# Four self-attention stages: turned banks before weighing, and two identity products ahead of each wait

### What does this kernel compute?

```python
# layer 1, over the context: keys and values are [context, x]
attn = jnp.einsum('bhnd,bhmd->bhnm', q * scale, k)
attn = jax.nn.softmax(attn, axis=-1)
out = jnp.einsum('bhnm,bhmd->bhnd', attn, v) ; out @ w_proj.T + b_proj
# layer 1 feed-forward block and layer 3: causal
scores = jnp.where(mask, -jnp.inf, q @ k.T)
attn = jax.nn.softmax(scores / np.sqrt(HEAD_DIM), axis=-1)
# layer 2: a bias by distance
probs = jax.nn.softmax(scores + bias[None], axis=-1)
```

### What does the change do?

In every unit TensorE now turns the odd bank before it weighs the earlier unit, not after. Two identity products (`stream`), until now only in the stage with distances, are issued in all four stages ahead of the wait for the even bank's scaling. The output product moves ahead of the odd bank's turning in the stage over the context (there with the turning of x) and in the stage with distances; in the causal stages it stays behind the scores. VectorE takes the context rows (`take_context`) behind the second inversion, not ahead of the first.

```diff
@@ turn_probs
                 else:
                     pe.wait_ge(pT_even.sem, pT_even.done(g))
-                if alibi and i == 0:
+                if i == 0:
                     stream(pe, core, t_ps[:, 0, :], 2)
                 pe.wait_ge(scaled.sem, scaled.done(2 * g + i))
@@ unit of TensorE
+                    ends_one = u == OUT and begun_out(b, first)
+                    if ends_one and (alibi or kt == 2):
+                        out(b - BEHIND, j if BEHIND == 2 else 1 - j, *out_after(b, left))
+                    if kt == 2 and u == NP - 1 and left == 2:
+                        turn(b + 2, j)
+                    if u > 0 or not first:
+                        turn_probs(turned[0], turned[2], 1)
                     if u > 1 or not first:
                         weigh(*weighing)
-                    if u > 0 or not first:
-                        turn_probs(turned[0], turned[2], 1)
-                    if alibi and u == OUT and begun_out(b, first):
-                        out(b - BEHIND, j if BEHIND == 2 else 1 - j, *out_after(b, left))
                     if u < NP - 1:
                         score(b, j, u + 1)
                     elif left:
                         score(b + 1, 1 - j, 0)
-                    if not alibi and u == OUT and begun_out(b, first):
-                        out(b - BEHIND, j if BEHIND == 2 else 1 - j, *out_after(b, left))
-                    if u == NP - 1 and left == 2:
+                    if ends_one and not alibi and kt == 1:
+                        out(b - BEHIND, j, *out_after(b, left))
+                    if kt == 1 and u == NP - 1 and left == 2:
                         turn(b + 2, j)
@@ unit of VectorE
-                    if u < 2 and not first:
-                        take_context(b - 1, 1 - j, u)
                     invert(b, u, 0)
                     if u > 0 or not first:
                         copy_probs(*((b, u - 1) if u else (b - 1, NP - 1)))
                     invert(b, u, 1)
+                    if u < 2 and not first:
+                        take_context(b - 1, 1 - j, u)
```

### Where does the old version spend its time?

How to read it: one execution, slowest core, us unless ns; L and a number is a source line. 1 busy time by engine, 2 the same in 40 slices (tenths; PEclk the granted TensorE clock), 3 DMA queues, 4 the chain that set the end, 5 groups by cost and what they waited for, 6 DMA issues and landing times.

```text
span 3023.3 us, 73372 instructions
## 1 busy us (share of the span) xinstructions
PE 2703.8 (89%) x26317; PEld 2221.8 (73%) x26317; DVE 1684.5 (56%) x3627; ACT 1414.9 (47%) x4543; POOL 1434.3 (47%) x1645
## 2 busy tenths in 40 slices
PE   7898998569989989969987989999996996999999
PEld 6777777446666657659985867787875995768888
DVE  7999999654456655564436753333333224555633
ACT  4666656434456657742227852223232335763210
POOL 3777777633367665543335652323322334663320
PEclk9999999779999989969998999999995997999999
DMA  3000000100000000141111020000016111010100
GB/s 100 3 2 2 2 2 2 56 30 1 24 16 14 17 20 1 56 143 46 48 65 51 0 96 12 7 10 10 7 33 243 36 34 52 0 49 29 53 10 20
DMA packets 75153, 106.26 MB, mean 35 GB/s; under 512 B 11024, under 2 KB 54672, under 8 KB 74656
## 3 DMA queue, kind: packets, MB, share of 16 engines
q1 hardware_dynamic: 68960, 86.68, 8.7%
q0 software_dynamic: 5952, 16.26, 1.7%
HBM read 88.50 MB, written 14.42 MB: 34 GB/s over the span
## 4 chain that ended last, share of the span: by engine, by line
PE 62%; DVE 6%; POOL 5%; issue 4%; ACT 3%; DMA 1%; SPq 1%; DVEq 0%; ACTq 0%; POOLq 0%
PE e_out_ps L2532 5%; PE up_ps L2512 4%; PE t_ps L683 4%; PE turn_ps L2512 4%; PE s_ps L667 4%; PE bank_a L1579 3%; PE bank_b L1579 3%; PE bank_d L720 2%; PE bank_a L629 2%; PE frame_ps L1658 2%; POOL probs L584 2%; PE bank_b L1595 2%; PE bank_d L637 2%; PE bank_a L1595 2%; ACT probs L817 2%
## 5 line engine op out<-in xcount | busy, mean ns | idle before, releaser
L584 POOL TENSOR_TENSOR probs<-probs,inv 128x512 f32<-128x512 f32 x320 | 328.1, 1040 | 262.6 <-DVE inv L942 262.2
L3473 POOL TENSOR_TENSOR hc<-h,bc 128x1024 f32<-128x1024 f32 x128 | 302.0, 2360 | 112.5 <-DVE h L3754 85.3
L817 ACT ACTIVATE probs<-s_ps,negmax 128x128 f32<-128x128 f32 (+1 forms) x768 | 297.6, 414 | 8.3 <-DVE negmax L902 6.3
L3754 DVE TENSOR_TENSOR_SCAN h<-da,dbu_ps 128x1024 f32<-128x1024 f32 x128 | 292.5, 2286 | 11.2 <-DVE dbu_ps L3766 4.6
L683 PE MATMUL t_ps<-ident,probs 128*128 128x128 f32 x1280 | 207.8, 286 | 39.6 <-POOL probs L584 31.2
L683 PEld LDWEIGHTS t_ps<-ident,probs 128*128 128x128 f32 x1280 | 140.8, 142 | 101.5 <-POOL probs L584 38.3
L3701 ACT ACTIVATE da<-dta_ps 128x1016 f32<-128x1016 f32 x128 | 130.3, 1018 | 149.0 <-PE dta_ps L3563 148.7
L3563 PE MATMUL dta_ps<-dt,a_spread 32*128 32x128 f32 x2048 | 153.2, 289 | 43.6 <-ACT da L3701 20.8
L902 DVE TENSOR_REDUCE negmax<-s_ps 128x4 f32<-128x1024 f32 (+1 forms) x128 | 156.6, 1224 | 46.0 <-PE s_ps L667 44.7
L2437 POOL DMA_INDIRECT rows<-expert_rows_in,row_from x62 | 80.8, 1303 | 211.4 <-PE x_ps L2505 195.1
L3563 PEld LDWEIGHTS dta_ps<-dt,a_spread 32*128 32x128 f32 x2048 | 128.7, 191 | 67.0 <-ACT da L3701 30.6
(11 more groups left out here) (512 smaller groups left out, 6889.2 us busy)
## 6 DMA issues: line engine op xcount, KB each, us to landing
cT<-in_ctx_turned SPq DMA_DIRECT2D x32, 256.0 KB, 2.6
w_down<-in_L_ffn_w SPq DMA_DIRECT2D x8, 1024.0 KB, 11.8
w_up<-in_L_ffn_w SPq DMA_DIRECT2D x8, 1024.0 KB, 13.0
c_in<-in_ctx SPq DMA_DIRECT2D x16, 256.0 KB, 2.7
w_gate<-in_L_ffn_w SPq DMA_DIRECT2D x8, 512.0 KB, 7.0
w_up<-in_L_ffn_w SPq DMA_DIRECT2D x8, 512.0 KB, 8.8
w_down<-in_L_ffn_w SPq DMA_DIRECT2D x8, 512.0 KB, 8.8
w_gate<-expert_rows_out SPq DMA_DIRECT2D x8, 512.0 KB, 6.5
```

Source lines behind the costliest of these rows:

```text
L584: pool.tensor_tensor(probs[:, u % 2, i], probs[:, u % 2, i], inv[:, u % 2, HB * i:HB * (i + 1)].unsqueeze(2).broadcast_to([P, HB, W]), ALU ...
L817: last = act.activation(probs[:, u % 2, i, k, :], src, ACT.Exp, bias=negmax[:, u % 2, at], accum_out=sums[:, u % 2, at])
L3473: pool.tensor_tensor(hc[:, s % 4], h[:, s % 2], bc[:, j, 1, :].unsqueeze(1).broadcast_to([P, 2 * G, P]), ALU.mult).then_inc(hc_ready.sem, 1)
L3754: dve.tensor_tensor_scan(flat(h[:, s % 2]), flat(da[:, s % 4]), dbu_ps[s % 2][:, :, :, :].rearrange("p i g t -> p (i g t)"), 0.0, ALU.mult ...
```

### How long did it take before?

| | |
|---|---|
| time, median of 3 | 3023.95 us (3023.87 to 3025.72) |
| the profiled execution | 3025.05 us, span 3023.3 us |
| PE busy over the span | 2703.8 us (89%) |
| DVE, ACT, POOL busy | 1684.5, 1414.9, 1434.3 us |
| mean granted clock of PE | 0.946 of full speed |

### What was predicted before the run?

TensorE's fixed order was taken to set the pace, with short waits on VectorE and GpSimd. 3024 + 6 + 12 + 11 came near 3053, lowered to 3046 us for overlap and clock; range 3018 to 3062 us.

### Faster or slower?

Run time went up by 0.76%.

| | before | after |
|---|---|---|
| time, median | 3023.91 us (3021.53 to 3025.72, 4 runs) | 3046.41 us (3041.27 to 3048.61, 4 runs) |
| ratio to before, 95% interval | | 1.0076 (1.0064 to 1.0088) |
| span of the profiled execution | 3023.3 us | 3046.8 us |

The change costs 0.76%. The page of the kernel after shows the added work, and the waits that went and came. The first line here is of its part on busy time, the second of its part on groups (busy, mean ns | idle time before, and what ended most of it).

A forecast was written before the change was run, and what follows sets the result against it.

The forecast's parts named there:

- waits for VectorE's copy of the keys: Stage with distances: output product right after the key projection idles TensorE about 1 us an item, +12 us in sum.
- In the other units the identity products fill a wait for GpSimd, at no cost: Stage over the context: added identity products are hidden in the units other than the later ones, costing nothing.
- the loss of 11 us: Stage over the context: later copy of the values and later scores cost +11 us over 16 items.
- The chain by way of the copy of the values: Over the context: later weighing delays VectorE's values copy, then inversion, GpSimd's scaling and next turning; about 0.4 us an item.
- the 0.4 us forecast: Over the context: about 0.4 us an item lost where VectorE's copy of the values waits for the weighing.
- the 0.3 us set down for later scores: Over the context, later units: output product and weighing ahead push the scores back, perhaps 0.3 us an item.
- 0.1 us a unit, +6 us: Causal stages: identity products mostly fall into waits; 0.1 us a unit stays open over 64 units, about +6 us.
- The forecast's way to the faster side: Earlier odd bank, freed inversion, unbroken weighing save 0.1 us in 160 units, products hidden: 3008 us; chance of faster 0.18.
- a steadier clock: First causal stage: a steadier clock may give some time back; no separate size given.
- the 7 us taken off: Whole kernel: from near 3053 to 3046 us, for terms overlapping existing waits and a possibly steadier clock.

The follow-up runs named there:

- order alone: Changed kernel without the added identity products and, in the stage with distances, with the output product behind the weighing: 3019.46 us, ratio to the kernel before 0.9991.

### Why was the prediction right in its sum and wrong in its shares?

**The main cause.** The kernel became 22.5 us slower (3023.91 to 3046.41 us). With the two added identity products taken out again it took 3028.73 us, 17.7 us less; with only the output product of the stage with distances put behind the weighing, 3036.32 us, 10.1 us less; with both, 3019.46 us, the time of the kernel before within its interval (0.9982 to 1.0001). So the loss is the identity products, for about two thirds, nearly all of it in the stage over the context (258.42 us between its first and last output product with them, 240.83 us without), and the early output product in the stage with distances, for about one third. The new order of turning and weighing by itself costs nothing that can be measured.

**The stage with distances: right in mechanism, near in size.** The forecast was that the output product, now straight behind the key projection, waits for VectorE's copy of the keys for about 1 us an item, +12 us in all. The eleven waits read were 0.97 us each and the stage took 10.6 us more between its first output product and its last (151.36 to 161.98 us). With the output product behind the weighing the item fell from 11.63 to 10.96 us.

**The stage over the context: the sum near, the reason wrong.** The step that failed is "In the other units the identity products fill a wait for GpSimd, at no cost"; the loss of 11 us was put down to the order, by way of VectorE's copy of the values and the later scores. The runs showed the reverse. The order alone leaves the item at 16.55 us (16.56 before); between the stage's output products it is worth +0.7 us, and the products +17.6 us. The products take 0.55 us four times an item, 2.2 us. The waits that they could fill in the kernel before were 0.16 us, one too short to be listed, 0.35 us and none, some 0.6 us an item, so "at no cost" did not follow from that trace. Their share that is not covered is 1.25 us an item with the new order (16.55 to 17.80) and 0.92 us with the old one (16.56 to 17.48).

The chain by way of the copy of the values is real: with the new order and no added products, the turning behind it waited 0.74 us for GpSimd, not 0.35 us, and the unit of the value projection, one of the item's four, took 4.53 us, not 4.09 us, about the 0.4 us forecast. The unit that turns x became longer, too, by 0.22 us, not far from the 0.3 us set down for later scores. But the unit of the query and key projections and that of the output product became shorter by 0.28 and 0.37 us, which the forecast did not look at. With the products added as well, the unit of the value projection is the only one where they are free (4.53 to 4.49 us); the others pay 0.48, 0.51 and 0.30 us. The new order makes the products dearer by 0.3 us an item, and why stays open. In the changed kernel an odd bank's turning waits 0.55 us for ScalarE's copy, but with the products taken out it waits as long (11 such waits, 6.0 us), so the products do not bring that wait. The identity products of one unit wait 0.21 us for VectorE's copy, which they do not with the old order; that this is part of the 0.3 us was not shown. The term was +11 us; measured between the output products, it was +18.3 us.

**The causal stages: mis-sized.** 0.1 us a unit, +6 us, were allowed for the products. Measured: -1.2 and +1.2 us. The mechanism was right, and there was more to fill than was allowed for: in the last causal stage of the kernel before, weight loads waited 0.51 us ahead of the value projection and 0.35 us ahead of the query projection in each item, and with the products added to that kernel, 0.45 us from their start to that of the turning behind them, twice an item, neither wait is listed any more and the item took 11.30 in place of 11.23 us. In that stage the new order gives 0.09 us an item (11.23 to 11.14 us, order alone) and the products take 0.18 us (11.14 to 11.32 us). The forecast's way to the faster side, 0.1 us a unit from the order, was seen in the causal stages alone and at less than half of that: with the order alone an item of two units took 11.59 in place of 11.65 us in the first and 11.14 in place of 11.23 us in the last.

**The clock: named, without a size.** That a steadier clock may give some back in the first causal stage stood as a remark. The handover into that stage shortened by 3.2 us, with a granted clock of 0.97 in place of 0.87 there. With the products added to the kernel before, the clock was 1.00 and the handover 4.7 us shorter. The products aren't the only thing that goes with it: in the changed kernel without the added products the clock there was 0.95 and the handover 1.7 us shorter than before the change. Each of these is one profiled execution, and no run changed the clock by itself.

**The sum.** 3046 us was forecast, 3046.41 measured. The terms were +12, +11 and +6 us, near 3053 us, less 7 us for overlap and the clock that no row gave a size. They came out as +10.6, +18.3 and 0, with 3.2 us back from the handover. That the number agrees to 0.4 us is luck: the products' cost over the context was missing, the causal stages' cost wasn't there, and the 7 us taken off happened to meet what was left.

### What carries over to other kernels?

Filler products ahead of a wait are free only in so far as the wait is as long as they are, in every unit; on an engine that is busy for 94% of its time, first list the wait at each place where they would stand (here 0.6 us an item for 2.2 us of products). Before a product is moved up beside its neighbours, look at what its semaphores wait for: the steps between a producer and its consumer may be what hides another engine's copy. To judge a change of order in a periodic schedule, measure the period; a single wait that grows proves little, as others shrink with it.

### What did the runs show of the hardware?

TensorE's clock fell though none of its waits just before was longer than 1.66 us. In the kernel before, the granted clock was 0.65 and then 0.50 between the stage over the context and the first causal one (1103 to 1111 and 1111 to 1119 us). From 1089 us on, four turnings had waited 0.60, 1.09, 0.60 and 1.66 us for GpSimd, and the weighing behind the last of them was the first to be slow (1.08 us, not 0.65 us). Eight products of the query projection took 2.07 us there, not 1.06 us as inside the stage.

```profile
1105.04 0.73 PE L683 MATMUL t_ps<-ident,probs 128*128 128x128 f32 x4 [1.66 <-POOL probs L584]
1105.70 1.08 PE L709 MATMUL o_ps<-pT,v 128*32 128x128 f32 x16
...
1114.42 2.07 PE L629 MATMUL bank_a<-xT,wq 128*128 128x128 f32 x8 [0.95 <-ACT xT L781]
```

With the identity products added and nothing else, the same handover had a granted clock of 1.00 and was 4.7 us shorter (35.07 against 39.76 us). The Trainium skill, page "TensorE: Matmul & The Clock Gate", section "Part 1: The HAM clock gate (the "warmup" mystery)", lists two states that one will see, 1.2 GHz when TensorE is idle or cold and 2.4 GHz when it is busy, and names a third that sets in only when a third core on the same die starts dense matmuls; here one core runs. The 0.50 of that stretch and the 1.00 in the middle of the stages agree with the two; the values between are taken here as averages over stretches that hold both.
